# Metaformer with two attention layers: the order of two means on TensorE and of VectorE's turn in the joined exit stage

## The diff under test

On TensorE the stages 5 (head mean) and 2 (first mean) change places. On VectorE the order within a step becomes 6, 4, 2, 5, 3, 1, 0: head scale, addition of the residual, first centre, head centre, first scale and affine, skip, scale. It was 6, 5, 4, 3, 2, 1, 0. No instruction is added or taken away.

```diff
@@ block.tensor
             lagged(pe,TILES,[mean_square,mix,lambda i,p:nm.pe_mean(pe,i,p),lambda i,p:nm.pe_var(pe,i,p),project,head_mean,lambda i,p:hm.pe_var(pe,i,p),head_rows,spare,spare,spare],
-                   order=(7,6,4,3,5,2,1,0))
+                   order=(7,6,4,3,2,5,1,0))
@@ block.vector
-            lagged(dve,TILES,[scale,add_skip,lambda i,p:nm.dve_centre(dve,i,p),norm,add_x,lambda i,p:hm.dve_centre(dve,i,p),lambda i,p:hm.dve_scale(dve,i,p),spare,spare,spare,spare],last_first=True)
+            lagged(dve,TILES,[scale,add_skip,lambda i,p:nm.dve_centre(dve,i,p),norm,add_x,lambda i,p:hm.dve_centre(dve,i,p),lambda i,p:hm.dve_scale(dve,i,p),spare,spare,spare,spare],order=(6,4,2,5,3,1,0))
```

## The program it belongs to

```python
y = y * jax.lax.rsqrt(jnp.mean(y * y, -1, keepdims=True) + 1e-05) * rms_w
ym = y @ W_out + skip_scale * xs
ym = _layernorm(ym, ln_w, ln_b)          # the first norm, "n" in the kernel
x = x + (ym @ proj_w + proj_b)
xn = _ln_t(x)                            # the second norm, the head's, "h" in the kernel
h = xn @ W_gat                           # and its products with att_src, att_dst: the table's rows
```

## The kernel as it stood

| | before |
|---|---|
| median of 3 runs | 17012.78 us |
| profiled execution, its own time | 17003.46 us |
| span of its profile | 17001.7 us |
| TensorE matmul busy | 7102.4 us (42%) |
| VectorE busy | 7702.4 us (45%) |
| ScalarE busy | 4686.0 us (28%) |
| GpSimd busy | 9327.9 us (55%) |
| head rows' matmuls (L2272), first and last start | 10676.2 us and 11363.9 us |

### Its profile

One profiled execution on the slowest core, in us unless ns is written; L12 is line 12 of the kernel. 1 busy time (PEld: TensorE's weight loads), 2 busy tenths in 40 slices (PEclk: granted clock), 3 DMA queues, 4 the chain that ended last, 5 costly groups with the idle time before them and its releaser, 6 DMA issues. The chain is left out here.

```text
span 17001.7 us, 239888 instructions
## 1 busy us (share of the span) xinstructions
PE 7102.4 (42%) x88554; PEld 3996.5 (24%) x88554; DVE 7702.4 (45%) x12056; ACT 4686.0 (28%) x8157; POOL 9327.9 (55%) x9811
## 2 busy tenths in 40 slices
PE   0169830135312212228899998861221221221216
PEld 0123310123101101114455555320110110110115
DVE  9988657654211111137799998431111111111126
ACT  0123233322101101118666665640110110110104
POOL 0012477777777777763011110347777777777765
PEclk9589865567656656669999999985665665665658
DMA  1011221134222222225211111442222222222227
GB/s 49 0 47 45 58 71 20 21 82 128 74 53 59 63 52 60 63 78 188 95 50 52 50 52 49 144 120 53 59 63 53 59 63 52 60 63 52 60 64 235
DMA packets 940101, 1174.32 MB, mean 69 GB/s; under 512 B 369892, under 2 KB 584901, under 8 KB 919877
## 3 DMA queue, kind: packets, MB, share of 16 engines
q1 hardware_dynamic: 396964, 576.07, 10.5%
q10 hardware_dynamic: 225888, 444.68, 7.7%
q0 software_dynamic: 316480, 142.21, 7.0%
HBM read 638.87 MB, written 523.25 MB: 68 GB/s over the span
## 5 line engine op out<-in xcount | busy, mean ns | idle before, releaser
L1007 POOL DMA_INDIRECT g_got<-table,g_ring x8192 | 7744.4, 945 | 2517.0 <-issue 2490.3
L1312 DVE TENSOR_TENSOR g_z<-g_gs,g_wide 128x512 f32<-128x512 f32 x64 | 44.0, 688 | 5359.1 <-DMA g_gs<-rows 5359.1
L1048 PE MATMUL g_ffn<-g_xn,g_w 128*128 128x512 f32 x1024 | 559.9, 691 | 3969.5 <-ACT g_hid L1062 3939.1
L1268 ACT ACTIVATE g_wide<-g_z 128x512 f32<-128x512 f32 x64 | 38.5, 601 | 6078.1 <-DVE g_z L1312 6078.1
L1048 PE MATMUL g0s_turn<-g_xn,g_w 128*128 128x512 f32 x1024 | 559.1, 690 | 2667.7 <-ACT g0s_ei L1062 2666.6
L573 POOL DMA_INDIRECT m2b_got<-dst,k_blki x256 | 260.2, 1017 | 2023.4 <-DVE m2b_le L585 1964.9
L1048 PEld LDWEIGHTS g_ffn<-g_xn,g_w 128*128 128x128 f32 x1024 | 191.6, 216 | 4291.7 <-ACT g_hid L1062 4192.5
L1048 PEld LDWEIGHTS g0s_turn<-g_xn,g_w 128*128 128x128 f32 x1024 | 191.6, 216 | 2989.1 <-ACT g0s_ei L1062 2918.1
L573 POOL DMA_INDIRECT cb_got<-dst,k_blki x256 | 251.5, 982 | 723.2 <-DVE cb_le L585 651.2
L1067 DVE TENSOR_TENSOR g_y<-g_ffn,g_b 128x512 f32<-128x512 f32 x256 | 177.1, 692 | 995.3 <-PE g_ffn L1054 967.6
L311 DVE TENSOR_TENSOR g0s_keys<-g0s_keys,g_wide 128x1024 f32<-128x1024 f32 (+1 forms) x354 | 460.3, 1300 | 355.3 <-ACT g_wide L449 355.3
(11 more groups left out here) (460 smaller groups left out, 19487.6 us busy)
## 6 DMA issues: line engine op xcount, KB each, us to landing
g_got<-table,g_ring POOLq DMA_INDIRECT x8192
ffn<-g_y ACTq DMA_DIRECT2D x128, 1024.0 KB, 4.9
g_yin<-ffn SPq DMA_DIRECT2D x128, 1024.0 KB, 6.2
rows<-g_got SPq DMA_DIRECT2D x512, 192.0 KB, 1.9
g_gs<-rows ACTq DMA_DIRECT2D x64, 1536.0 KB, 6.3
state<-g_out ACTq DMA_DIRECT2D x64, 1536.0 KB, 5.4
g_xn<-xn ACTq DMA_DIRECT2D x128, 256.0 KB
g_xin<-x SPq DMA_DIRECT2D x128, 256.0 KB
```

The lines of the kernel that those rows point to most:

```text
L1007: pool.indirect_dma_start(self.got[:,par,k,:],None,self.table,bass.IndirectOffsetOnAxis(ap=self.ring[:,par,k:k+1].bitcast(u32),axis=0)).th ...
L1048: TE.matmul(self.hP[:,f,:],self.w1[:,e,f*P:f*P+P],self.xs[:,par,:],start=True,stop=True).then_inc(self.up,1)
```

## Forecast, written ahead of the run

ScalarE's fixed order with its waits for VectorE was taken to bound the step; 1.94 us won less 1.25 us paid, about 0.7 us over some 56 steps, made 40 us less: 16972 us, range 16955 to 17006 us.

## Measured

The edit hardly moved the run time (-0.27%).

The kernel takes 16977.65 us (median of 10 runs, 16957.09 to 16988.3) against 17024.53 us before (10 runs, on the same chip); the ratio is 0.9973, with a 95% interval of 0.9964 to 0.9982. That is 46.9 us less; 16972 us had been predicted. The profiled execution's span went from 17001.7 to 16969.5 us.

What follows compares the result with a forecast made beforehand.

Steps and rivals of the forecast that it cites:

- What bounds the step: In the changed stage no engine is full; ScalarE's fixed order, with its waits for VectorE, closes the 11.29 us step.
- The gain: ScalarE before the first square: its 1.94 us wait vanishes, as VectorE's first centre no longer waits for the first root.
- The price: VectorE's residual addition and first centre, run before the head centre, push it and the head square back about 1.25 us.
- The step that failed: On TensorE, the gain needs the first mean early, ahead of the mean that waits for the copy; no size given.
- The size: Net per step of the stage: 1.94 - 1.25, about 0.7 us; over some 56 full steps 40 us.
- The way to the other side: 1.25 us paid, TensorE product too late, nothing won: 56 steps lose 70 us, about 17083 us; slower by over 0.2%: 0.09.

## Looking back

### Why the prediction was right, and which step of it failed

The prediction was 16972 us, faster; measured were 16977.65 us, 46.9 us less than before (ratio 0.9973). The mechanism named as the cause was right: taking VectorE's first centre out of the wait for ScalarE's first root won more than delaying the head centre cost. That the two times lie within 6 us is in part luck: the prediction started from 17012.78 us, a median of 3 runs, where the 10 runs give 17024.53 us (11.8 us more), and it took off 40 us where 46.9 us were won, and the two misses offset each other.

- **What bounds the step.** It said that no engine is full and that ScalarE's fixed order, with its waits for VectorE, closes the step. This held. With only TensorE's order changed the kernel took 17000.1 us against 16999.95 us before; with only VectorE's order changed it took 16957.24 us (ratio 0.9972), the whole effect. In "Perfetto Trace Analysis", section "Identifying the Most-Contended Engine", the Trainium skill ranks VectorE and ScalarE by occupancy, and warns that matmul busy time is a bad measure of how close TensorE is to its roofline, for which the matmuls' FLOPs against the peak and the weight loads' busy share are to be taken. The trace of before fits this as far as busy times go (the FLOPs were not set against the peak here): in 560 us of the stage the matmuls show 458.9 us, but weight loads 176.4 us, ScalarE 350.9 us and VectorE 281.5 us, and taking away a gap of ScalarE's shortened the step, where moving TensorE's gap did not.
- **The gain.** It said that the first centre no longer waits for the first root, so ScalarE's 1.94 us before the first square vanish. This is the main cause of the outcome, and was shown: first root to first square went from 3.31 to 1.24 us in the mean. With the first centre moved ahead of the first scale and affine, the head centre left where it was, and TensorE's new order in place, a step fell from 11.28 to 9.19 us and the kernel took 16872.03 us against 16999.95 us (ratio 0.9925).
- **The price.** It said that the residual's addition and the first centre, put ahead of the head centre, cost about 1.25 us a step on the same loop. Measured were 1.26 us (10.45 us against 9.19 us a step, with and without them ahead). With the addition alone ahead, and nothing won back, a step took 11.94 us and the kernel 17038.58 us, 38.6 us more than before. So the change gives back more than half of what its better part wins.
- **The step that failed.** It said that the gain needs the first mean early on TensorE, ahead of the mean that waits for the copy. It does not. With VectorE's new order and the old TensorE order the kernel had the whole gain, at 10.44 us a step; there the first mean ended at 11012.75 us and the first centre started at 11014.11 us, 1.36 us later, because VectorE first waits for the head root (2.03 us idle in the changed kernel), and then scales and adds. TensorE's 2.19 us of idle time before the head mean were slack; the new order alone left 1.33 us of them there, put 0.90 us before the projection, and won nothing.
- **The size.** It took 1.94 - 1.25, about 0.7 us a step over 56 steps, 40 us. The net was 0.83 us (11.28 - 10.45); 56 such steps are 46.5 us of the 47.1 us by which the stage became shorter. The term mis-sized is the gain: with the price left out the step fell by 2.09 us (11.28 - 9.19) and not by 1.94 us. The 1.94 us were the shorter of two alternating waits (the other is 2.01 us), and an idle time leaves out that ScalarE's next activation overlaps the end of the one before where it has not to wait. Counted from start to start, first root to first square fell by 2.07 us in the mean, and the activation behind it starts 0.02 us sooner.
- **The way to the other side.** The loss of 70 us needed a product of TensorE that comes too late. TensorE did get new waits (63.7 us in 60 times before the projection for the affine, 31.4 us in 47 times before the head's rows for the head centre; before the change 4.1 and 5.2 us), and in nearly every full step none of them made VectorE or ScalarE wait. In 2 of the 56 the feared thing happened in small: the step took 10.74 us and not 10.49. The rows of one of them in the changed kernel:

```profile
11090.04 1.91 PE L128 MATMUL m_n_mean<-m_ym,m_mw 128*128 128x512 f32 x2
...
11091.74 1.40 PE L128 MATMUL m_meanP<-m_xo,m_mw 128*128 128x512 f32 x2
...
11093.18 0.69 DVE L138 TENSOR_TENSOR m_h_cen<-m_xo,m_meanP 128x512 f32<-128x512 f32 x1 [0.15 <-PE m_meanP L128]
```

The granted clock was 0.50 of the full one from 11086 to 11092 us, the lower of the two levels, 1.2 GHz. The first mean took 1.91 us and not 1.02, the head mean behind it ended at 11093.14 us, and VectorE waited 0.15 us for it. In the kernel before, where the head mean stands ahead of the first mean, the first mean too took more than 1.5 us in ten steps between 10780 and 11200 us, and no step there took more than 11.29 us.

### What to carry to other kernels

Where engines run in order and wait on each other in turn, walk the loop from one instruction to its next occurrence and price a reordering by start-to-start distances along it: two distances, 2.07 us won and 1.26 us paid in the mean, told the change of the step (0.83 us) to 0.02 us, where the idle time of one step (1.94 us) fell short. An engine's longest gap is worth filling only if something waits for what is put there; TensorE's 2.19 us were not, at 17000.1 against 16999.95 us. A reordering that wins should be taken apart into its moves: here the move that takes one operation out of the wait for another engine was worth 2.09 us a step, and what rode along cost 1.26 us of it.

### What the runs showed of the hardware

- A VectorE operation placed ahead of one that ScalarE waits for costs less than its own duration. The addition shows 0.74 us and the centre 0.68 us, but the next operation starts 0.66 and 0.59 us after their starts (11008.13 to 11008.79, 11008.79 to 11009.38): neighbours overlap by 0.08 to 0.09 us when neither waits.
- The same holds on ScalarE: the head square shows 0.63 us, and the first root starts 0.53 us after it (11010.10 to 11010.63). A wait that is taken away so gives back about a tenth of a microsecond more than its idle time.
- The granted TensorE clock does not explain the outcome: as a share of the full 2.4 GHz, in 560 us of the stage from 10720 us, it was 0.95 before, 0.96 after, 0.98 with VectorE's order alone and 1.00 with TensorE's order alone, which is the one that gained nothing. The two steps of 10.74 us cost some 0.25 us each, 0.5 us of the stage.
